# Experts, q/k preparation and a softmax in two parts laid out in one fixed schedule

### What is the reference?

```python
x = x + linear_attention(LN(x), wq, wk, wv, wo)   # 16 heads of 128, 4 kv heads, rope, decay; chunks of 64
x = x + experts(LN(x))
x = x + softmax_attention(LN(x))                  # 16 heads of 16, rope, causal over all 1024 tokens
x = x + experts(LN(x))                            # the same weights again

def experts(x):   # every expert is computed for every token; the gates are zero for 6 of 8
    p = softmax(x @ router_w + router_b); top2 = top_k(p, 2), normalised -> gates [tokens, 8]
    y = gelu(einsum('bsh,ehd->ebsd', x, expert_w) + expert_b)      # 8 experts, 256 x 256
    return einsum('bse,ebsd->bsd', gates, y) @ out_w + out_b
```

### What was edited?

- Stage 1 keeps only the experts of chunks 0 and 1, moved to its last two steps. Everything behind it is one list of slots, `slots`, sorted by a planned place in us; all engines walk this list.
- The softmax has two parts: queries 0 to 511 for all four groups (24 max and 24 exp pieces), then queries 512 to 1023 (56 and 56). The number of pieces is the same as before, 80 and 80. The first part can start when four chunks are prepared; the experts and q/k preparation of chunks 4 to 7 lie beside it, and the output projection and second experts of chunks 0 to 3 beside the second part. Those of chunks 4 to 7 stand behind it.
- PSUM banks come from a table: scores take pairs of banks 0 to 3, weighing has bank 7, everything else shares banks 4 to 6 while scores are running and 0 to 6 otherwise. A slot waits for the slots that held its banks before.
- The values lie in one tile with a column of ones per head, so that the copies into `v_group` and `o_now` on GpSimd are gone. `gelus` holds four experts instead of eight.

The diff, cut to its core:

```diff
-        v_tok = sb("v_tok", [P, NC, D], F32)
-        v_group = sb("v_group", [P, 2, NC, GB, 32], F32)
-        max_part = sb("max_part", [P, GB, HALF * NC], F32)
-        max_all = sb("max_all", [P, 2, 2, NC], F32)
-        max_halves = sb("max_halves", [P, 4, 2, HALVES, NC], F32R)
+        v_all = sb("v_all", [P, NC, HB * VALUE + 32 - VALUE], F32)
+        max_part = sb("max_part", [P, 2, HALF, TILES], F32)
+        max_all = sb("max_all", [P, 2, TILES], F32)
+        max_halves = sb("max_halves", [P, 4, 2, 2, HALVES, TILES], F32R)
...
+        def unit_tiles(f):
+            if f == 0:
+                return [[(0, 0), (1, 0)], [(2, 0)], [(3, 0)]]
+            return [[(t, 0)] for t in range(TILES, NC)] + [[(4, 1), (5, 1)], [(6, 1)], [(7, 1)]]
+        max_pieces = [(u, tiles) for u in range(HALF * PAIRS) for tiles in unit_tiles(u // PAIRS)]
+        exp_pieces = [(f, g, kb, pairs) for f in range(HALF) for g in range(NG) for kb in range((f + 1) * TILES)
+                      for pairs in ([[0, 1]] if (f + 1) * W - kb * P <= W // 2 else [[0], [1]])]
+        quads = [(f, g, kb) for f in range(HALF) for g in range(NG) for kb in range((f + 1) * TILES)]
+        unit_end = [sum(1 for v, _ in max_pieces if v <= u) for u in range(HALF * PAIRS)]
+        HALF_MAX = unit_end[PAIRS - 1]
+        HALF_EXP = sum(1 for piece in exp_pieces if piece[0] == 0)
...
+        GAP, TICK, TAIL_GAP = 3.4, (2.1, 2.1), 2.5
+        def moe_slots(n, at, gaps):
+            e = [at + 4.7 + gap for gap in gaps]
+            yield from [(at, "stats", n), (at + 0.5, "moments", n), (at + 0.9, "rsqrt", n), (at + 1.9, "normalize", n),
+                        (at + 2.4, "turn_norm", n), (at + 2.8, "copy_norm", n), (at + 3.3, "low_norm", n),
+                        (at + 4.0, "route", n), (at + 4.9, "logits", n), (at + 5.1, "choose", n),
+                        (at + 5.3, "locate", n), (at + 5.5, "name", n), (at + 5.6, "shares", n)]
+            for j in range(4):
+                yield e[j], "expert", 4 * n + j
+                yield e[j] + 1.5, "bias", 4 * n + j
+                yield e[j | 1] + 2.3 + 0.1 * (j % 2), "gelu", 4 * n + j
+            yield from [(e[1] + 3.5, "mix_two", n), (e[1] + 3.7, "mix", 4 * n + 1), (e[3] + 3.5, "mix", 4 * n + 2),
+                        (e[3] + 4.0, "mix", 4 * n + 3), (e[3] + 5.2, "turn_mixed", n), (e[3] + 5.6, "copy_mixed", n),
+                        (e[3] + 5.0, "base", n), (e[3] + 6.2, "project", n), (e[3] + 7.3, "residual", n)]
+        def moe_length(gaps):
+            return 4.7 + gaps[3] + 7.8
+        def soft_slots(c, at):
+            yield from [(at, "soft_stats", c), (at + 0.4, "soft_moments", c), (at + 0.8, "soft_rsqrt", c),
+                        (at + 1.8, "soft_normalize", c), (at + 2.3, "soft_turn", c), (at + 2.7, "soft_copy", c),
+                        (at + 3.3, "qk", c), (at + 5.1, "v", c), (at + 5.2, "qk_bias", c), (at + 6.0, "v_bias", c),
+                        (at + 6.1, "cos", c), (at + 6.5, "sin", c), (at + 7.6, "rot_add", c),
+                        (at + 9.0, "high", 2 * c), (at + 9.8, "low", 2 * c), (at + 9.6, "high", 2 * c + 1),
+                        (at + 10.4, "low", 2 * c + 1)]
+            for k in range(4):
+                yield at + 10.3 + 0.6 * k, "stack", 4 * c + k
+                yield at + 11.0 + 0.6 * k, "keep", 4 * c + k
+        SOFT, SOFT_GAP = 14.5, 7.0
+        def schedule():
+            plan = []
+            even = [GAP * j for j in range(4)]
+            starts, soft_at = [0.0] * HALF, -SOFT_GAP
+            for n in range(NC):
+                soft_at += SOFT_GAP
+                if n >= EARLY:
+                    at = 4 * GAP * (n - EARLY)
+                    plan += moe_slots(n, at, even)
+                    soft_at = max(soft_at, at + moe_length(even))
+                plan += soft_slots(n, soft_at + 1.0)
+                if n % TILES == TILES - 1:
+                    starts[n // TILES] = soft_at + SOFT
+            plan += [(3.0, "pads", 0), (9.0, "casts", 0)]
+            place = {}
+            for f in range(HALF):
+                tick = TICK[f]
+                lead = 2 * len(unit_tiles(f)) + 4
+                first_max, first_exp = f * HALF_MAX, f * HALF_EXP
+                m0 = max(starts[f], place.get("max", 0.0))
+                for j in range(first_max, len(max_pieces) if f else HALF_MAX):
+                    at = m0 + tick * (j - first_max)
+                    u = max_pieces[j][0]
+                    place["max"] = at + tick
+                    plan += [(at, "score_max", j), (at + 0.7, "read_max", j)]
+                    if j + 1 == unit_end[u]:
+                        plan += [(at + 1.9, "stage", u), (at + 2 * tick, "turn_max", u), (at + 2 * tick + 0.3, "copy_max", u)]
+                e0 = m0 + tick * lead
+                if f:
+                    e0 = max(e0, place["exp"] + tick)
+                for i in range(first_exp, len(exp_pieces) if f else HALF_EXP):
+                    at = e0 + tick * (i - first_exp)
+                    place["exp"] = at
+                    plan += [(at + 0.2, "score_exp", i), (at + 0.8, "exponent", i)]
+                    if i in masked:
+                        plan.append((at + 2.0, "clear", i))
+                    q = quad_of(i)
+                    if i == quad_pieces(q)[-1]:
+                        plan.append((at + 2 * tick + 0.4, "weigh", q))
+                        _, g, kb = quads[q]
+                        if kb + 1 == (f + 1) * TILES:
+                            k = NG * f + g
+                            plan += [(at + 2 * tick + 1.6, "sums", k), (at + 4 * tick + 0.5, "outs", k),
+                                     (at + 4 * tick + 1.2, "divide", k)]
+                            place["sums", f] = at + 4 * tick + 2.5
+            pairs = [0.0, 2.4, 12.2, 14.6]
+            close = [TAIL_GAP * j for j in range(4)]
+            for c in range(NC):
+                f, at = c // TILES, 0.0
+                if f == 0:
+                    at, gaps = place["sums", 0] + 25.0 * c, pairs
+                else:
+                    at, gaps = place["sums", 1] + 4 * TAIL_GAP * (c - TILES), close
+                    at = max(at, before + 4 * TAIL_GAP)
+                before = at
+                plan += [(at - 1.0, "soft_base", c), (at, "turn_out", c), (at + 0.5, "copy_out", c), (at + 1.0, "out", c),
+                         (at + 2.2, "soft_residual", c)]
+                plan += moe_slots(NC + c, at + 2.8, gaps)
+            ordered = sorted(range(len(plan)), key=lambda a: plan[a][0])
+            limits = starts[0], place["exp"] + 2 * TICK[1]
+            return [plan[a][1:] for a in ordered], [plan[a][0] for a in ordered], limits
...
+        PAIR_OF_BANKS = ("score_max", "score_exp")
+        SAME_BANK = {"route": "turn_norm", "project": "turn_mixed", "out": "turn_out", "qk": "soft_turn"}
+        NARROW = ("turn_norm", "route", "turn_mixed", "project", "soft_turn", "v", "turn_out", "out")
+        ONE_BANK = NARROW + ("qk", "expert", "stack", "outs", "turn_max")
+        def psum_homes():
+            homes, held, used = {}, {}, {}
+            for turn, (slot, place) in enumerate(zip(slots, places)):
+                kind = slot[0]
+                if kind in PAIR_OF_BANKS:
+                    choices = [(2 * b, 2 * b + 1) for b in (0, 1)]
+                elif kind in SAME_BANK:
+                    choices = [(homes[SAME_BANK[kind], slot[1]][0],)]
+                elif kind in ONE_BANK:
+                    choices = [(b,) for b in ((4, 5, 6) if scores_from <= place <= scores_to else range(7))]
+                else:
+                    continue
+                banks = min(choices, key=lambda banks: max(used.get(b, -1) for b in banks))
+                before = []
+                for b in banks:
+                    if b in held and held[b] not in before:
+                        before.append(held[b])
+                    held[b], used[b] = slot, turn
+                homes[slot] = banks[0], before
             return homes
-        homes = score_homes()
+        homes = psum_homes()
...
-        def pipeline(eng, step, stages, first=0, left_out=0):
-            for s in range(first, stages):
-                step(*chunks_at(s, stages))
-            with eng.Fori(stages, NC) as i:
-                step(*[i - k if k else i for k in range(stages)])
-            for s in range(NC, NC + stages - 1 - left_out):
-                step(*chunks_at(s, stages))
+        def linear_chunks(eng, step):
+            step(0, None, None)
+            step(1, 0, None)
+            with eng.Fori(2, NC - EARLY + 1) as i:
+                step(i, i - 1, None)
+            for k in range(EARLY):
+                lin = NC - EARLY + k
+                step(lin + 1 if lin < NC - 1 else None, lin, k)
...
-            for g in range(NG):
-                for p in range(2):
-                    sp.wait_ge(maxT_ready, 2 * g + p + 1)
-                    for h in range(2):
```

(206 more changed lines are left out.)

756 lines of the change are left out of this document (277 added, 479 removed).

### What does the profiler show before the change?

The page is one execution under the profiler, slowest core; times in us unless marked ns, Lnnn a source line. Parts: engine busy times, 40 slices in busy tenths (PEclk is TensorE's granted clock), DMA queues, the critical chain, the costliest instruction groups (busy, mean ns, idle before and its releaser), DMA issues.

```text
span 637.5 us, 9733 instructions
## 1 busy us (share of the span) xinstructions
PE 561.3 (88%) x3056; PEld 378.8 (59%) x3056; DVE 395.5 (62%) x843; ACT 260.2 (41%) x489; POOL 226.9 (36%) x364
## 2 busy tenths in 40 slices
PE   4799999999999999999977876888898978689995
PEld 3467676776867768677755544544343423368883
DVE  4756556465564655656346787797787840168885
ACT  4545434244242342431412333115565667334542
POOL 2607236072260631616315445002121221346652
PEclk9999999999999999999989799557999998799998
DMA  8920000000000000000300000000000000000000
GB/s 274 389 110 1 1 1 2 1 0 0 0 0 0 0 0 0 0 0 0 117 1 1 0 1 1 1 3 2 2 3 2 2 3 1 1 1 17 8 17 25
DMA packets 8126, 15.69 MB, mean 25 GB/s; under 512 B 1568, under 2 KB 5280, under 8 KB 7584
## 3 DMA queue, kind: packets, MB, share of 16 engines
q1 hardware_dynamic: 8096, 15.31, 6.8%
HBM read 14.12 MB, written 1.05 MB: 24 GB/s over the span
## 4 chain that ended last, share of the span: by engine, by line
PE 66%; DVE 11%; ACT 6%; POOL 6%; issue 6%; DMA 2%; SPq 2%; DVEq 0%; POOLq 0%; ACTq 0%
PE banks L974 9%; PE banks L880 7%; PE banks L882 7%; PE banks L881 7%; PE banks L1187 5%; ACT exps L823 5%; PE banks L961 5%; PE banks L944 4%; PE banks L874 4%; PE banks L963 4%; PE banks L952 4%; DVE max_part L1552 3%; PE banks L1168 3%; PE banks L1144 2%; PE banks L936 2%
## 5 line engine op out<-in xcount | busy, mean ns | idle before, releaser
L1552 DVE TENSOR_REDUCE max_part<-banks 128x2 f32<-128x768 f32 (+2 forms) x80 | 87.3, 1116 | 19.1 <-PE banks L1154 14.0
L823 ACT ACTIVATE exps<-banks 128x1024 f32<-128x1024 f32 (+1 forms) x80 | 71.7, 939 | 44.8 <-PE banks L1168 44.6
L702 ACT ACTIVATE gelus<-biased 128x512 f32<-128x512 f32 x64 | 40.1, 629 | 87.1 <-DVE biased L1368 86.4
L595 POOL TENSOR_SCALAR_AFFINE_SELECT exps<-exps 128x256 f32<-128x256 f32 (+1 forms) x48 | 23.4, 495 | 132.3 <-ACT exps L823 132.3
L1368 DVE TENSOR_TENSOR biased<-banks,expert_bias 128x512 f32<-128x512 f32 x64 | 44.4, 729 | 26.4 <-PE banks L882 24.7
L974 PE MATMUL banks<-wo_sb,oT 128*128 128x256 f32 x256 | 59.0, 379 | 0.0
L1144 PE MATMUL banks<-kT_all,qT_all 64*128 64x384 f32 (+3 forms) x192 | 43.3, 476 | 15.0 <-ACT exps L823 11.1
L464 POOL TENSOR_SCALAR moe_var<-moe_mv 128x1 f32<-128x1 f32 x16 | 4.4, 276 | 145.2 <-DVE moe_mv L1264 145.2
L880 PE MATMUL banks<-expert_high,moe_xnT 128*128 128x512 f32 x128 | 55.1, 430 | 0.4 <-DVE biased L1368 0.4
L974 PEld LDWEIGHTS banks<-wo_sb,oT 128*128 128x128 f32 x256 | 47.6, 190 | 9.7 <-issue 3.8
L481 POOL TENSOR_TENSOR q_rot<-rot_c,rot_s 128x512 f32<-128x512 f32 x32 | 42.4, 1326 | 29.9 <-DVE rot_c L1278 28.9
(11 more groups left out here) (158 smaller groups left out, 1194.9 us busy)
## 6 DMA issues: line engine op xcount, KB each, us to landing
wq_raw<-in_wqT SPq DMA_DIRECT2D x4, 512.0 KB, 7.7
expert_raw<-in_expert_w SPq DMA_DIRECT2D x1, 2048.0 KB, 13.5
wo_sb<-in_woT SPq DMA_DIRECT2D x1, 2048.0 KB, 13.7
wkv_raw<-in_wkvT SPq DMA_DIRECT2D x2, 512.0 KB, 5.0
intra_sb<-in_intra SPq DMA_DIRECT2D x1, 1024.0 KB, 8.9
expert_bias<-in_expert_b SPq DMA_DIRECT2D x1, 1024.0 KB, 14.1
out<-xs SPq DMA_DIRECT2D x8, 128.0 KB, 1.7
xs<-in_x SPq DMA_DIRECT2D x1, 896.0 KB, 10.8
```

Of the source, the lines that this page charges most:

```text
L823: act.activation(exps[:, e % EXPS, :, 0:n * len(pairs)], two_banks[homes["exp", g, i][0]][:, :, 0:n * len(pairs)], ACT.Exp).then_inc(exp_d ...
L1552: dve.tensor_reduce(dst, src, AX.X, ALU.max).then_inc(max_read, 1)
```

### What were the times without the change?

| | before |
|---|---|
| time, median of 3 runs | 638.7 us (638.39 to 640.0) |
| profiled execution: its own time, and its span | 638.96 us, span 637.5 us |
| PE busy | 561.3 us (88%), 3056 matmuls |
| DVE busy | 395.5 us (62%) |
| ACT busy | 260.2 us (41%) |
| POOL busy | 226.9 us (36%) |
| PE share of the chain that ended last | 66% |
| mean granted TensorE clock | 0.943 |

### What was predicted before the run?

TensorE was taken to set the linear stage's pace, with nothing full from 310 to 560 us. 638.7 - 25 (idle filled) - 14 (clock) - 2 (copies) + 7 (new waits) = about 605, said as 602 us; 8 in 10 between 580 and 626.

### Did it help?

Run time went up by 20.0%.

The kernel became slower: 766.6 us (765.1 to 767.7) against 638.9 us, a ratio of 1.1995 [1.1969, 1.2021], where 602 us was forecast. The profiled execution has a span of 764.9 us.

A forecast was written before the change was run, and what follows sets the result against it.

The forecast's parts named there:

- The experts of five chunks leave the linear stage: Linear stage: ends about 42 us earlier without experts of chunks 2 to 6, at most 8.4 us each; 7 us new waits.
- Half of the 49.5 us in which TensorE idles between 310 and 560 us is filled: Preparation and softmax, 310 to 560 us: moved experts and tail fill half of TensorE's idle time, gaining 25 us.
- The denser work returns 14 us of clock: From 310 to 560 us: TensorE's 200.47 us would be about 172 at full clock; 14 of these 28 us counted.
- my sum: Whole kernel: 638.7 - 25 - 14 - 2 + 7 = about 605 us, set at 602 us for the order's own spacing.
- The last chunks run densely at TensorE's pace: Tail: dense last chunks still run at TensorE's pace and the drain stays; no gain or loss counted.
- The copies on GpSimd go: Copies of values and outputs on GpSimd vanish; 2.1 us was waited for them, counted as 2 us gain.
- The way to the other side: Five in-order queues: a late exponential or bank stalls experts behind it, clock stays low, near 650 us; slower given 0.09.

### Why was the prediction wrong?

The main cause, by the experiments: work laid beside other work in this single fixed list did not fill gaps, but was paid for more dearly than where it had stood. With the experts of chunks 0 to 6 back in the linear stage and the whole tail behind the softmax, the kernel took 703.0 us instead of 766.6 us. That is half of the 127.7 us lost. The exponentials then span 157 us instead of 262. Over the whole kernel the loss is 69.5 us of TensorE's idle time and 57.9 us of its busy time, the latter for nearly the same matmuls (3064 for 3056) at a lower clock.

**The experts of five chunks leave the linear stage, which ends about 42 us earlier, less 7 us of new waits, and cost behind it what they cost in it.** Wrong in both prices. The stage ended 19 us earlier, at 307 instead of 326 us, where 35 us was expected. I took 8.4 us per chunk from the dense tail as what a chunk of experts costs anywhere. In the linear stage a step took 40.5 us with experts and 36.7 us without, so they cost 3.8 us each. They were 6.6 us of TensorE's busy time per step; without them it waited 2.8 us more, mostly for VectorE's state and for GpSimd's rotated q. A 98% busy engine did not mean that all its work was on the clock's account: without the experts it was 91% busy. Behind the stage the same five chunks cost 49 us, 9.8 us each: with them put back alone the kernel took 736.6 us, 30.0 us less, although its linear stage was 19 us longer.

**Half of the 49.5 us in which TensorE idles between 310 and 560 us is filled.** Wrong in sign, and this is the step that turned the forecast over. TensorE's idle time over the span rose from 76.2 to 145.7 us. Putting the output projection and second experts of four chunks beside the softmax saved 45 us at the end and lengthened the stretch of the exponentials by 73 us; without it the kernel took 737.9 us. All engines walk one list, sorted by planned places, and TensorE is in order. When it reached a slot before its input was there (a normalised chunk, a copied output, mixed experts: 20.5 us in 10 waits, the longest 3.1 to 4.1 us), the scores behind it waited, and with them ScalarE.

**The denser work returns 14 us of clock.** Wrong in sign. The mean granted clock fell from 0.943 to 0.897, which is 158 us at 1.2 GHz against 73 us. In the stretch of the exponentials it was 0.83 for 0.92, with TensorE waiting many times, and the average expert matmul of the page's first expert line took 504 ns for 430 ns. How much of the 57.9 us of added busy time is a consequence of the gaps was not separated in the new kernel. In the kernel before, one pair of score banks less shows the size that this can have: 7.4 us more idle time in the stretch of the exponentials came with 15.6 us more busy time.

**The table switches were not in my sum.** With GELU replaced by Exp, which leaves one table, the kernel took 738.5 us, 28.2 us less. About 6 us of this came before the first exponential, at a higher clock and with only one switch gone from that stretch, for a reason that is not shown; the rest, about 22 us, is 17% of the loss. The trace has 25 loads of 1283 ns between the two functions, against 3 before. The Trainium skill, page "ScalarE: Activation LUTs", section "What ACT_TABLE_LOAD costs", gives the same 1283 ns and adds about 1380 ns of drain for each switch. The trace agrees with the load; the added drain it does not show, as an exponential at 584.95 us ends at 585.76, the load starts at 585.78 and the GELU at 587.08. The stretch of the exponentials became 24 us shorter for 22 loads, 1.1 us each, which also fits the load alone.

**The score banks were not in my sum either.** The table of banks leaves two pairs for scores instead of three. In the kernel before, that edit alone cost 25.6 us (664.2 us), and the exponentials spanned 151 us for 128. In the new softmax TensorE's largest wait is for the maxima that free a pair, 16.7 us, and it rises to 28.6 us when the tail is taken out. The second largest, 12.1 us for the exponentials, went with the switches: with one table it was 1.7 us. What the missing pair costs in the new kernel was not measured alone.

**The last chunks run densely at TensorE's pace.** Wrong. In a kernel with nothing beside the tail TensorE was busy for 67.68 of 80 us, against 50.00 of 50 us in the tail before: the new list gives up the step by which the old pipeline transposed a chunk ahead of its router, and TensorE waits about 1.07 us for it in each chunk. That kernel had the experts back, the tail last, the preparation first and three score pairs, and still took 689.3 us: about 14 us of the remaining 51 us came before the first exponential, 7 us in the exponentials and 30 us behind them. The wait for the router's input is 8.5 of these 30 us. The old tail also began inside the softmax, and what that was worth was not measured.

**The copies on GpSimd go.** They did, and their 2.1 us did not matter.

**The way to the other side: one late slot stalls all behind it and the clock stays low, 650 us.** This was the mechanism, but it was given a chance of 0.09 and a loss of 11 us, where the kernel lost 127.7 us. It left out that the woven work brings its own switches and takes banks from the softmax.

The division of the softmax into two parts, as such, is not the cause: with everything else laid apart again the exponentials spanned 135 us for 128. The prices overlap (16 of the 25 switches go with the tail), so the 28 us of the switches, the 30 and 29 us of the moved experts and the moved tail and the 26 us of the banks are not to be summed; that the experts' and the tail's add was measured (58.7 us apart, 63.6 us together). Whether another order of the same list, with each transposition a chunk ahead, would make the weave pay was not tried.

### What carries over to other kernels?

Price work that is to be moved at both ends by rows of those stages: what the stage is shorter without it (compare two steps of the same loop, with and without), and what the new place pays. The busy time of the work gives neither: 6.6 us of busy time per chunk cost 3.8 us in one place and 9.8 us in the other. Before weaving two stages together, look for what they share besides the busy engine: activation tables, PSUM banks, and the steps that the old pipeline ran ahead; an in-order queue pays for each latency that is no longer covered by a step's distance.

### What did the runs show of the hardware?

A switch of ScalarE's table took 1.28 us and no visible time beside it, with the functions before and behind it up against the load.

The granted clock fell where TensorE had to wait more, with the matmuls unchanged: in the kernel before, taking one of three pairs of score banks away moved it from 0.92 to 0.85 in the stretch of the exponentials, and TensorE's busy time there rose from 106.9 to 122.5 us. A woven softmax with TensorE busy for 195 of 243 us (1157 matmul records) had a mean of 0.75, while one with 112 of 136 us busy (957) had 0.93, at nearly the same share of busy time. As the same work shows as more busy time at the lower clock, these two do not tell whether the gaps or the smaller amount of work made the difference. The second is this window, with the tail and the experts elsewhere:

```profile
444.00:580.00 136.00, 111.61 (x957) 48.66 (x955) 88.25 (x130) 80.11 (x100) 22.98 (x48) 0.93 0.01 2
```
